# Feed-forward of a decoder layer: gate magnitudes in PSUM, a ring of four banks, and halves of rows in the down projection

### What does this kernel compute?

```python
def act_qdq(x):                                   # 16-bit, one scale for the whole tensor
    scale = max(max(abs(x)) / 32767, 1e-12)
    return clip(round(x / scale), -32768, 32767) * scale
x    = act_qdq(x)
up   = act_qdq(x @ dequant(w_up).T)
gate = act_qdq(x @ dequant(w_gate).T)
sig  = clip(round(sigmoid(gate) * 65536), 0, 65535) / 65536
gate = act_qdq(gate * sig)
o    = act_qdq(gate * up)
y    = layernorm(x + o @ dequant(w_down).T)
```

### Which lines change?

The gate's magnitudes go to three PSUM banks as float32 and no longer into `gate16`; the ring of gate and up rows has four banks. ScalarE's magnitude pass of a batch waits until the product of the batch before has read the banks. Of the second quantisation's rounding, batch 1 moves from VectorE to ScalarE; the sign passes move behind it, that of the last batch between two roundings. The first batch's output is rounded and signed by halves of rows, the last batch is projected, normalised and stored by halves, its second half in a bank of its own. Two warm-up runs of TensorE replace one.

```diff
+        HRING = 4
+        gabs = ps[:, HRING:HRING + NI, :].rearrange("p i t -> p (i t)")
+        def down(b, first, end):
+            bank = B if b == B - 1 and first >= NHALF else b
+            return ps[:, bank, P * first:P * end]
...
 # sync
-            for b in range(B):
+            for b in range(B - 1):
                 sp.wait_ge(y_made, b + 1)
...
+            for h in range(2):
+                if h == 0:
+                    sp.wait_ge(y_made, B)
+                else:
                     sp.wait_ge(y_rest, 1)
+                sp.dma_start(out[B - 1, T // 2 * h:T // 2 * (h + 1)].rearrange("(n p) c -> p n c", p=P),
+                             y3[:, B - 1, NHALF * h:NHALF * (h + 1)]).then_inc(y_stored, 16)
...
 # gpsimd
-            for n in range(2 * B, 3 * B):
+            for n in range(2 * B, 3 * B - 1):
                 inv_std(n)
+            n = 3 * B - 1
+            for h in range(2):
+                c = slice(NHALF * h, NHALF * (h + 1))
+                pool.wait_ge(var_made, n + 1 + h)
+                link(g.tensor_scalar(veps[:, c], mv[:, n, c, 1], EPS, None, ALU.add))
+                ins = g.tensor_tensor(rstd[:, n, c], veps[:, c], half[:, c], ALU.pow)
+                if h == 0:
+                    link(ins)
+                    link(g.tensor_tensor(shiftn[:, n, c], mv[:, n, c, 0], rstd[:, n, c], ALU.mult))
+                    ins = g.tensor_scalar(shiftn[:, n, c], shiftn[:, n, c], -1.0, None, ALU.mult)
+                ins.then_inc(rstd_made, 1)
...
 # scalar
-                s.activation(gate16[:, b], gate16[:, b], ACT.Abs).then_inc(gabs_made, 1)
+                if b >= 1:
+                    act.wait_ge(gabs_read, b)
+                else:
+                    act.wait_ge(x2T_read, B)
+                s.activation(gabs, gate16[:, b], ACT.Abs).then_inc(gabs_made, 1)
...
-            for b in range(2):
-                s.activation(signs[b], up[:, b], ACT.Sign).then_inc(osign_made, 1)
             act.wait_ge(scales_h, 1)
-            for b in range(2, B):
+            for b in range(1, B):
                 s.activation(gate16[:, b], gate[:, b], ACT.Copy, scale=col(FH)).then_inc(h16_made, 1)
-            for b in range(2, B):
-                s.activation(signs[b], up[:, b], ACT.Sign).then_inc(osign_made, 1)
+            for b in range(B - 1):
+                product_sign(b)
             act.wait_ge(scales_o, 1)
-            for b in range(1, B):
-                s.activation(gate16[:, b], gate[:, b], ACT.Copy, scale=col(FO)).then_inc(o16_made, 1)
-            for b in range(B):
+            rounded(by_half(gate16[:, 0], 1), by_half(gate[:, 0], 1))
+            rounded(gate16[:, 1], gate[:, 1])
+            product_sign(B - 1)
+            for b in range(2, B):
+                rounded(gate16[:, b], gate[:, b])
+            for b in range(B - 1):
                 normalise(2 * B + b, z3, y3, y_made)
...
 # vector
-                product(b, gate16, sig16, 2)
+                product(b, gabs, sig16, 2, gabs_read)
...
-                if b < 2:
+                if b == 0:
                     link(v.tensor_scalar(gate16[:, b], gate[:, b], col(FH), None, ALU.mult))
...
-            for b in range(B + 1):
-                if b < B:
-                    signed(b)
-                if b >= 2:
-                    third_norm(b - 2)
-            third_norm(B - 1)
+            for h in range(2):
+                signed_half(h)
+            signed(1)
+            signed(2)
+            third_norm(0)
+            signed(B - 1)
+            third_norm(1)
+            third_norm(2)
+            third_norm(B - 1, range(NHALF))
+            third_norm(B - 1, range(NHALF, NT))
...
 # tensor
-                if k >= 6:
-                    pe.wait_ge(h_out, k - 5)
+                if k >= HRING:
+                    pe.wait_ge(h_out, k - HRING + 1)
...
-            for n in range(2, 5):
-                turn_max(n)
-            pe.wait_ge(h_out, 2 * B * NI)
-            warm_up(5, 10)
+            turn_max(2)
+            turn_max(3)
+            pe.wait_ge(h16_made, 1)
+            warm_up(HRING, 10)
+            turn_max(4)
+            warm_up(HRING, 6)
```

More of the change, by code:

```diff
@@ L319, in decoder_layer @@
         g16_made, g16_late, gabs_made, sig_made = sem("g16_made"), sem("g16_late"), sem("gabs_made"), sem("sig_made")
+        prod_made, gabs_read, half_made = sem("product_made"), sem("gate_abs_read"), sem("first_half_rounded")
         gsign_made, up_maxed, up_signed, osign_made = sem("gsign_made"), sem("up_maxed"), sem("up_signed"), sem("osign_made")
@@ L360, in decoder_layer, with by_half @@
         X2T_BANK = (4, 5, 6, 3)
+        HRING = 4
+        gabs = ps[:, HRING:HRING + NI, :].rearrange("p i t -> p (i t)")
         misc = ps[:, 7, :]
+        def down(b, first, end):
+            bank = B if b == B - 1 and first >= NHALF else b
+            return ps[:, bank, P * first:P * end]
+        def by_half(a, h):
+            return a.rearrange("p (i t) -> p i t", i=NI)[:, :, T // 2 * h:T // 2 * (h + 1)]
         @block.sync
@@ L428, in _ @@
                 sp.dma_start(shift[:, bs[0]:bs[-1] + 1, :], shifted(bs)).then_inc(shift_landed[g], 16)
-            for b in range(B):
+            for b in range(B - 1):
                 sp.wait_ge(y_made, b + 1)
-                if b == B - 1:
+                sp.dma_start(out[b].rearrange("(n p) c -> p n c", p=P), y3[:, b]).then_inc(y_stored, 16)
+            for h in range(2):
+                if h == 0:
+                    sp.wait_ge(y_made, B)
+                else:
                     sp.wait_ge(y_rest, 1)
-                sp.dma_start(out[b].rearrange("(n p) c -> p n c", p=P), y3[:, b]).then_inc(y_stored, 16)
-            sp.wait_ge(y_stored, 16 * B)
+                sp.dma_start(out[B - 1, T // 2 * h:T // 2 * (h + 1)].rearrange("(n p) c -> p n c", p=P),
+                             y3[:, B - 1, NHALF * h:NHALF * (h + 1)]).then_inc(y_stored, 16)
+            sp.wait_ge(y_stored, 16 * (B + 1))
         @block.gpsimd
@@ L710, in hidden_out @@
                 act.wait_ge(h_filled, k + 1)
-                s.activation(hid[:, kk // NI, (kk % NI) * T:(kk % NI + 1) * T], ps[:, k % 6, :], ACT.Copy).then_inc(h_out, 1)
+                s.activation(hid[:, kk // NI, (kk % NI) * T:(kk % NI + 1) * T], ps[:, k % HRING, :], ACT.Copy).then_inc(h_out, 1)
             def gate_sign(b):
@@ L741, in _, with product_sign, rounded @@
                 s.activation(up16[:, b], up[:, b], ACT.Abs, scale=col(FU)).then_inc(u16_made, 1)
-            for b in range(2):
+            act.wait_ge(scales_h, 1)
+            for b in range(1, B):
+                s.activation(gate16[:, b], gate[:, b], ACT.Copy, scale=col(FH)).then_inc(h16_made, 1)
+            def product_sign(b):
                 s.activation(signs[b], up[:, b], ACT.Sign).then_inc(osign_made, 1)
-            act.wait_ge(scales_h, 1)
-            for b in range(2, B):
-                s.activation(gate16[:, b], gate[:, b], ACT.Copy, scale=col(FH)).then_inc(h16_made, 1)
-            for b in range(2, B):
-                s.activation(signs[b], up[:, b], ACT.Sign).then_inc(osign_made, 1)
-            act.wait_ge(scales_o, 1)
-            for b in range(1, B):
-                s.activation(gate16[:, b], gate[:, b], ACT.Copy, scale=col(FO)).then_inc(o16_made, 1)
-            for b in range(B):
-                normalise(2 * B + b, z3, y3, y_made)
+            def rounded(dst, src):
+                s.activation(dst, src, ACT.Copy, scale=col(FO)).then_inc(o16_made, 1)
+            for b in range(B - 1):
+                product_sign(b)
+            act.wait_ge(scales_o, 1)
+            rounded(by_half(gate16[:, 0], 1), by_half(gate[:, 0], 1))
+            rounded(gate16[:, 1], gate[:, 1])
+            product_sign(B - 1)
+            for b in range(2, B):
+                rounded(gate16[:, b], gate[:, b])
+            for b in range(B - 1):
+                normalise(2 * B + b, z3, y3, y_made)
+            act.wait_ge(rstd_made, 3 * B)
+            for t in range(NHALF):
+                ins = s.activation(y3[:, B - 1, t, :], z3[:, B - 1, t, :], ACT.Identity, bias=shiftn[:, 3 * B - 1, t:t + 1],
+                                   scale=rstd[:, 3 * B - 1, t:t + 1])
+            ins.then_inc(y_made, 1)
         @block.vector
@@ L785, in max_unit, with norm_stats @@
                         .then_inc(mparts_made, 1)
-            def norm_stats(n, z):
-                for t in range(NT):
+            def norm_stats(n, z, tiles=range(NT)):
+                for t in tiles:
                     ins = v.bn_stats(stats[:, t, :], z[:, t, :])
                 link(ins)
-                for t in range(NT):
+                for t in tiles:
                     ins = v.bn_aggr(mv[:, n, t, :], stats[:, t, :])
@@ L1053, in hidden_max, with product @@
                                        apply_absolute_value=True)
-            def product(b, a16, b16, row):
```

(66 more changed lines are left out.)

### What did one profiled run look like?

The page is one execution under the profiler, slowest core; times in us unless marked ns, Lnnn a source line. Parts: engine busy times, 40 slices in busy tenths (PEclk is TensorE's granted clock), DMA queues, the critical chain, the costliest instruction groups (busy, mean ns, idle before and its releaser), DMA issues.

```text
span 260.1 us, 3530 instructions
## 1 busy us (share of the span) xinstructions
PE 187.4 (72%) x1052; PEld 100.6 (39%) x1054; DVE 194.6 (75%) x602; ACT 144.8 (56%) x247; POOL 82.0 (32%) x112
## 2 busy tenths in 40 slices
PE   7877899769986998999797767366999401106980
PEld 2343135325633545465265243344443100002970
DVE  5698976974699777965811794987487999898992
ACT  2643545845674566476542010075889993996244
POOL 5002002340127423632670400171001599200083
PEclk9995569997999999999977756555899955555896
DMA  3806410270006300000000003000000000000014
GB/s 83 266 21 142 144 38 24 66 193 2 3 27 138 101 4 1 7 0 4 0 0 0 0 0 79 18 9 0 0 0 1 3 0 0 0 0 1 0 40 121
DMA packets 7363, 9.99 MB, mean 38 GB/s; under 512 B 1017, under 2 KB 5197, under 8 KB 7057
## 3 DMA queue, kind: packets, MB, share of 16 engines
q1 hardware_dynamic: 7089, 9.70, 13.9%
q10 hardware_dynamic: 256, 0.08, 0.2%
HBM read 7.45 MB, written 2.24 MB: 37 GB/s over the span
## 4 chain that ended last, share of the span: by engine, by line
PE 47%; DVE 31%; issue 11%; DMA 4%; POOL 3%; ACT 3%; SPq 1%; ACTq 0%; POOLq 0%; DVEq 0%
PE ps L1174 7%; PE ps L1381 6%; PE ps L1196 6%; PE ps L1393 4%; DVE masked L773 4%; DVE early_q L1057 3%; PE ps L1152 3%; DVE stats L790 3%; DVE amax L1052 2%; PE ps L1209 2%; PE ps L1220 2%; PE ps L1263 2%; DVE early_x L1078 2%; PE ps L1267 2%; PE ps L1131 2%
## 5 line engine op out<-in xcount | busy, mean ns | idle before, releaser
L773 DVE CUSTOM_DVE_ANT_0 masked<-ps,maskf 128x128 bf16<-128x128 f32 (+3 forms) x128 | 57.0, 487 | 18.3 <-PE ps L1196 17.8
L554 ACT ACTIVATE early_p<-ps 128x384 f32<-128x384 f32 (+1 forms) x96 | 47.6, 527 | 30.9 <-PE ps L1152 16.7
L1196 PE MATMUL ps<-kstack,early_q 96*128 96x128 bf16 (+3 forms) x128 | 34.9, 333 | 11.1 <-DVE mpos L773 8.2
L507 POOL TENSOR_SCALAR_AFFINE_SELECT early_p<-early_p 128x512 f32<-128x512 f32 (+1 forms) x24 | 18.9, 791 | 60.2 <-ACT early_p L554 60.2
L1365 PE MATMUL ps<-ident,amax 128*128 128x128 f32 x10 | 3.6, 455 | 30.3 <-DVE amax L1017 30.3
L473 POOL TENSOR_SCALAR veps<-mv 128x4 f32<-128x4 f32 x12 | 4.6, 380 | 65.4 <-DVE mv L793 65.2
L1174 PE MATMUL ps<-early_p,vaug 128*32 128x512 f32 (+3 forms) x256 | 23.8, 470 | 1.4 <-POOL early_p L507 1.4
L1152 PE MATMUL ps<-early_q,kstack 99*128 99x512 bf16 (+1 forms) x64 | 23.6, 387 | 0.2 <-ACT early_q L646 0.2
L1381 PE MATMUL ps<-early_z,wT 128*128 128x512 f32 x48 | 22.5, 623 | 1.6 <-ACT early_p L711 1.5
L1196 PEld LDWEIGHTS ps<-kstack,early_q 96*128 96x128 bf16 x128 | 11.6, 105 | 30.3 <-DVE mpos L773 21.3
L537 POOL TENSOR_TENSOR early_p<-early_p,x1b 128x512 f32<-128x512 f32 x6 | 9.7, 1644 | 26.6 <-DVE amax L1052 26.6
(11 more groups left out here) (186 smaller groups left out, 434.9 us busy)
## 6 DMA issues: line engine op xcount, KB each, us to landing
early_q<-q_parts SPq DMA_DIRECT2D x18, 128.0 KB, 3.8
q_parts<-q SPq DMA_DIRECT2D x9, 128.0 KB, 1.7
early_xT<-in_xT_dram SPq DMA_DIRECT2D x4, 256.0 KB, 3.5
out_dram<-early_z SPq DMA_DIRECT2D x4, 256.0 KB, 2.3
wraw<-in_ffn_dram SPq DMA_DIRECT2D x1, 576.0 KB, 3.8
early_x<-in_dft_dram SPq DMA_DIRECT2D x2, 256.0 KB, 5.9
early_x<-in_idft_dram SPq DMA_DIRECT2D x1, 512.0 KB, 4.1
shift<-wrapped_weights SPq DMA_DIRECT2D x1, 480.0 KB, 3.7
```

The source lines that it names most:

```text
L507: g.affine_select(out=v, in_=v, compare_op=ALU.is_ge, fill=0.0, base=0, pattern=pattern, channel_multiplier=-1).then_inc(probs_ready, 1)
L554: s.activation(probs[:, n % RING, 0:w], ps[:, n % AHEAD, 0:w], ACT.Exp, scale=SCALE).then_inc(exp_done, 1)
L773: ins = v.tensor_tensor_reduce(masked[m % 2][:, j * w:(j + 1) * w], ps[:, 3 + m % 2, j * w:(j + 1) * w], maskf[:, T - w:T], 1.0, LOWEST, A ...
L1196: last = mm(o, qstack[b % 3][0:NS, h0 + h, P * t:P * (t + 1)], kstack[b % 3][0:NS, 0:w], start=True, stop=True)
```

### How fast was the old version?

| | |
|---|---|
| median of 3 runs | 260.0 us (259.55 to 260.29) |
| profiled execution, its own time | 261.85 us |
| span of that execution | 260.1 us |
| granted clock of TensorE, mean | 0.808 |
| busy: TensorE, VectorE, ScalarE, GpSimd | 72%, 75%, 56%, 32% |
| 205 to 215 us: VectorE, ScalarE busy | 9.86, 9.97 of 10 us |
| 228 to 235 us: VectorE, ScalarE busy | 6.86, 7.00 of 7 us |
| 243 to 252 us: TensorE, VectorE busy | 9.00, 8.47 of 9 us |

### Faster or slower?

| | before | after |
|---|---|---|
| median, us | 259.77 (259.17 to 260.29, 4 runs) | 257.05 (256.87 to 260.93, 4 runs) |
| profiled execution, us | 261.85 | 257.04 |
| its span, us | 260.1 | 255.3 |
| granted clock, mean | 0.808 | 0.851 |

What follows compares the result with a forecast made beforehand. The prediction took VectorE's nearly gapless chain to bound the feed-forward stage. Its terms, -3.4 - 0.5 + 1.1 - 0.2 = -3.0 us, with some 0.4 us for ScalarE's sign pass, gave 257.4 us, range 256.2 to 259.6.

Steps and rivals of the forecast that it cites:

- The gate product falls from 2.61 to 1.76 us, four times: Feed-forward gate product: two 16-bit operands in one SBUF tile take 2.61 us; float32 magnitudes in PSUM should give about 1.76.
- The rival of the prediction, the unsigned operand: Gate product: the unsigned operand, still in SBUF, causes the 2.61 us; 3.4 us vanish, about 260.8 us; no separate chance.
- So 3.4 us are won: Feed-forward stage, first term: four shorter gate products on VectorE give back 3.4 us.
- ScalarE's magnitude pass can wait for the product without being late: Gate magnitudes: ScalarE must wait for the product before, but should finish while VectorE takes maxima; no loss counted.
- The rounding moved to ScalarE is worth half of its 1.02 us: Second term: a 1.02 us rounding leaves VectorE; ScalarE reaches it late, so half is counted, 0.5 us.
- The split of the first batch buys nothing, as VectorE remains full: Tail: splitting batch 0 starts TensorE sooner, but VectorE has the same work and remains full; no gain.
- The tail loses 1.1 us to GpSimd, some 0.4 us to ScalarE's sign pass and gains 0.2 us by a smaller store: Tail: GpSimd wait grows from 2.07 to about 3.1 us; sign pass may hold VectorE 0.4; smaller last store gains 0.2.

### Why the prediction came near, for partly wrong reasons

The forecast was 2.6 us less, 257.4 us; measured were 2.7 us less, 257.05 us. The main cause of the gain: the gate products stopped waiting for GpSimd. In the kernel before each of the four, with both operands in SBUF, ended 1.61 to 1.63 us after the GpSimd sign multiplication that it had run into, and took 2.61 us; with the magnitudes in PSUM it takes 1.76 us. With the magnitudes alone put back into SBUF, 1.87 us were given back of the 3.91 us that the stage had won between the maximum of the gate rows and the end. That the forecast lies so near the measured time is partly luck: the stage won 1.3 us more than forecast, and the medians show 1.2 us less than the stage.

Point by point:

- *The gate product falls from 2.61 to 1.76 us, four times.* The size was right (1.757 us), the reason wrong. The step that failed is that two operands in one SBUF tile cause the long product. With GpSimd's multiplication cut to one column, the unchanged product took 1.76 us; with magnitudes and sigmoid in two SBUF tiles and GpSimd at work it took 2.62 us. The rival of the prediction, the unsigned operand, falls by the first of these runs, where the operand stayed unsigned. The two product forms that were compared differed in a third thing, their neighbour: one ran while GpSimd multiplied, the other ran when GpSimd had finished. The Trainium skill has the rule on the page "SBUF — State Buffer", section "SBUF: two separate sides": VectorE and GpSimd share a port pair as an exclusive lock, which a VectorE operation takes if it has two SBUF inputs and GpSimd reads SBUF too, or if it runs in a 2-port mode, and the later one blocks. The traces agree: the products end a near constant 1.61 to 1.63 us after GpSimd's operation ends.
- *So 3.4 us are won.* They were (four times 0.857 us), but the same wait took 0.97 us back elsewhere, which the prediction did not count: with GpSimd and VectorE now in another phase, the last sigmoid rounding started 0.05 us behind a GpSimd multiplication and took 1.92 us instead of 0.95. With the multiplication cut to one column all four roundings take 0.95. Products and roundings together won 2.56 us.
- *ScalarE's magnitude pass can wait for the product without being late.* Right: no gate product waits for it in the kernel after.
- *The rounding moved to ScalarE is worth half of its 1.02 us.* Right, 0.42 us: VectorE then waits 0.67 us for ScalarE's rounding.
- *The split of the first batch buys nothing, as VectorE remains full.* The outcome agrees: the projection begins 1.80 us behind the output scale instead of 2.99, but VectorE's first pass over its output begins 6.95 us behind it, before 6.47. VectorE did not remain full, though: it waits 0.99 us for ScalarE's rounding of batch 2. No run undoes the split alone.
- *The tail loses 1.1 us to GpSimd, some 0.4 us to ScalarE's sign pass and gains 0.2 us by a smaller store.* Mis-sized: from the output scale to the end it lost 0.23 us. The last normalisation waited 2.61 instead of 2.07 us, 0.54 more: the forecast priced GpSimd's pass over the first half like a whole batch, 1.95 us, but it took 1.64 us (249.64 to 251.28), since the power of half the columns takes 0.71 instead of 1.04 us; the second half took 1.04 us (251.35 to 252.39) and not 1.3. From the start of the last normalisation to the end it took 2.88 instead of 3.56 us, 0.68 less and not 0.2: the smaller store accounts for about 0.4 us, and the rest comes from ScalarE's part of the last batch (0.88 us), which no longer ends last. VectorE's part grew by 0.37 us, near the forecast for the sign pass: it waits 0.99 us for ScalarE there, and no longer 0.32 us for TensorE.
- *Not seen at all:* two turns, in which TensorE makes a column of maxima a row. That of the gate's maximum moved ahead of one row of matmuls, which the diff above leaves out; this is worth 0.86 us (with it back at its old place the stage took 0.90 us more). The turn of the last maximum, up to the output scale, is 0.30 us shorter, and its two matmuls take 0.49 instead of 0.79 us. It follows ten warm-up matmuls (225.61 to 230.06 us), and the granted clock between 231.2 and 231.9 us was 1.00 (the 2.4 GHz level); in the kernel before TensorE had been idle for 10.8 us, and the clock was 0.50 (1.2 GHz) between 235.9 and 237.0 us. No run leaves out these warm-up matmuls alone.

The errors were of opposite sign: the forecast gain left out the 0.97 us lost at the sigmoid's rounding, counted 1.1 us too much loss at the tail, and missed 1.16 us at the turns. In the traces the stage gains 3.9 us, in a second pair of traces 3.8. That the medians show only 2.7 (2.0 to 3.5 by the interval) is not settled. The part ahead of the changed stage took between 193.2 and 195.5 us in five of the eight traces and up to 197.1 us in the others, and one stretch of code there that both kernels share took 4.79 us at a granted clock of 1.00 and 7.06 us at 0.68, so a few executions can hold such a difference. If the stage took in the timed executions what it took in the traces, the part ahead of it took about 192.9 us before and 194.1 us after, an estimate from the medians. Whether that is chance or a cost of the ring of four banks is open: from the rounding of x to the maximum of the gate rows it took 14.6 to 14.9 us with six banks and 14.1 to 15.0 us with four.

### What carries over to other kernels?

When one operation has two durations, list all that differs before choosing a cause, and look first at what the neighbour engines did at that moment: here adding start and duration of GpSimd's rows to those of VectorE gave a constant, and that constant was the answer. Such a wait stands in the profile as busy time (2.61 us for a product of 1.76 us), so an engine that looks full may be waiting. Moving one operand to PSUM freed the gate product from this wait, but the sigmoid's rounding, which remained in it, met GpSimd in a new phase and took 1.92 us instead of 0.95, so the gain has to be priced for all operations that GpSimd can hold up.

### What did the runs show of the hardware?

- The wait works in both directions. GpSimd's multiplication took 1.15 us alone and 2.66 us when a VectorE product with two SBUF operands held it up; the product took 1.76 us alone and 2.59 to 2.67 us when the multiplication held it up. In the tail GpSimd's first small operation took 1.64 us instead of 0.23 us, in the kernel before and after alike, and ended within 0.1 us of the sign multiplication that VectorE was running.
- Who starts first wins: the sigmoid's rounding that began 0.06 us ahead of a GpSimd multiplication took 0.95 us and the multiplication 1.91 us; the rounding that began 0.05 us behind one took 1.92 us and the multiplication 1.15 us.
- VectorE's product with maximum takes 1.76 us for 1536 columns, whether its operands are two 16-bit tensors in SBUF (with GpSimd idle) or float32 in PSUM and uint16 in SBUF (with GpSimd multiplying).
